# Plain f32 products for the first k and q, shared attention tiles and new step orders in a four-layer graph-attention kernel

**Trace summary.** How to read it: one execution, slowest core, us unless ns; L and a number is a source line. 1 busy time by engine, 2 the same in 40 slices (tenths; PEclk the granted TensorE clock), 3 DMA queues, 4 the chain that set the end, 5 groups by cost and what they waited for, 6 DMA issues and landing times.

```text
span 238.8 us, 8621 instructions; the slowest of 8 cores (234.3 to 238.8 us)
## 1 busy us (share of the span) xinstructions
PE 226.9 (95%) x3386; PEld 207.9 (87%) x3386; DVE 185.5 (78%) x411; ACT 164.3 (69%) x443; POOL 85.9 (36%) x110
## 2 busy tenths in 40 slices
PE   7999999998999999989999999999998999899973
PEld 7999998987998889879899999989887999788962
DVE  2167779966999799968699689778876778799863
ACT  4447545486574589895687979998957584866861
POOL 5030625255361553445012751702223525232430
PEclk9999999999999999999999999999999999999999
DMA  5990442172442001410301001001110110003022
GB/s 139 259 325 33 88 90 71 49 189 76 93 117 74 13 12 59 103 56 3 91 4 44 3 4 44 3 13 34 48 47 1 41 52 27 23 0 125 15 88 88
DMA packets 16567, 15.77 MB, mean 66 GB/s; under 512 B 1936, under 2 KB 12176, under 8 KB 16528
## 3 DMA queue, kind: packets, MB, share of 16 engines
q1 hardware_dynamic: 16528, 15.23, 22.9%
HBM read 9.20 MB, written 2.10 MB: 47 GB/s over the span
## 4 chain that ended last, share of the span: by engine, by line
PE 72%; DVE 8%; DMA 6%; SPq 5%; issue 4%; POOL 2%; ACT 1%; DVEq 0%; POOLq 0%; ACTq 0%
PE banks L1211 12%; PE banks L1212 10%; PE banks L1213 10%; PE banks L1437 6%; PE banks L1277 6%; PE banks L1304 5%; PE banks L1349 5%; PE banks L1332 4%; SPq L663 4%; DMA inv_wide_A<-inv_A 3%; PE banks L1446 2%; PE banks L1431 2%; DMA adj<-adj_dram 2%; PE banks L1425 2%; DVE weights_A L1116 2%
## 5 line engine op out<-in xcount | busy, mean ns | idle before, releaser
L811 ACT ACTIVATE banks<-banks 128x512 f32<-128x512 f32 x64 | 34.2, 585 | 18.0 <-PE banks L1314 17.7
L1088 DVE TENSOR_REDUCE shift_cols_A<-banks 128x4 f32<-128x512 f32 x32 | 20.1, 678 | 6.7 <-PE banks L1277 6.6
L1116 DVE SCALAR_TENSOR_TENSOR weights_B<-adj_t,banks 128x512 f32<-128x512 f32 x32 | 20.3, 682 | 5.4 <-ACT banks L811 5.4
L1116 DVE SCALAR_TENSOR_TENSOR weights_A<-adj_t,banks 128x512 f32<-128x512 f32 x32 | 20.2, 679 | 2.1 <-ACT banks L811 1.8
L1088 DVE TENSOR_REDUCE banks<-banks 128x4 f32<-128x512 f32 x32 | 20.2, 686 | 1.7 <-PE banks L1289 1.7
L734 POOL TENSOR_TENSOR xt_lo<-x_t,xt_hi 128x512 fp32r<-128x512 f32 x8 | 10.2, 1276 | 30.6 <-ACT xt_hi L840 30.6
L1211 PE MATMUL banks<-w_hi_v,xt_hi 128*128 128x256 f32 (+1 forms) x64 | 20.0, 312 | 0.0
L1211 PE MATMUL banks<-w_hi_f,xt_hi 128*128 128x258 f32 x64 | 19.7, 308 | 0.0
L1211 PE MATMUL banks<-xt_hi,w_hi_k 128*128 128x256 f32 x64 | 18.5, 289 | 0.9 <-DVE weights_A L1116 0.9
L1211 PE MATMUL banks<-xt_hi,w_hi_q 128*128 128x256 f32 x64 | 18.9, 296 | 0.0
L1212 PE MATMUL banks<-w_hi_v,xt_lo 128*128 128x256 f32 (+1 forms) x64 | 18.1, 284 | 0.0
(11 more groups left out here) (205 smaller groups left out, 747.9 us busy)
## 6 DMA issues: line engine op xcount, KB each, us to landing
scratch<-weights_dram SPq DMA_DIRECT2D x11, 256.0 KB, 5.8
x_t<-x_t_dram SPq DMA_DIRECT2D x8, 256.0 KB, 3.3
x_in<-x_dram SPq DMA_DIRECT2D x8, 256.0 KB, 4.1
inv_wide_A<-inv_A SPq DMA_DIRECT2D x32, 64.0 KB, 2.0
inv_wide_B<-inv_B SPq DMA_DIRECT2D x28, 64.0 KB, 1.9
out_dram<-scratch SPq DMA_DIRECT2D x7, 256.0 KB, 2.0
adj_t<-adj_t_dram SPq DMA_DIRECT2D x8, 128.0 KB, 6.0
adj<-adj_dram SPq DMA_DIRECT2D x8, 128.0 KB, 3.7
```

The costliest lines, as they stand in the source:

```text
L811: act.activation(bank[TURNED_BANKS[n]][:, :], bank[TURNED_BANKS[n]][:, :], ACT.Exp, scale=-1.0).then_inc(exped[where], 1)
L1088: dve.tensor_reduce(to, bank[NATURAL_BANKS[n]].rearrange("p (u m) -> p u m", u=UNITS), axis=AX.X, op=ALU.min).then_inc(maxed[where], 1)
L1116: dve.scalar_tensor_tensor(weights[where][:, n, :].rearrange(units, h=2), adj_t[:, G.late, :].unsqueeze(1).broadcast_to([P, 2, GROUP * P]) ...
```

**Starting point.**

| | before |
|---|---|
| median of 3 runs | 240.65 us (240.23 to 241.2) |
| the profiled execution: time, span of its slowest core | 240.58 us, 238.8 us |
| spans of the 8 cores | 234.3 to 238.8 us |
| TensorE busy | 226.9 us (95%) |
| VectorE busy | 185.5 us (78%) |
| ScalarE busy | 164.3 us (69%) |
| GpSimd busy | 85.9 us (36%) |
| DMA | 15.77 MB, mean 66 GB/s |

**Task.**

```python
# layer 0 (layer 2 is alike, with another bias and no output projection)
q, k, v = x @ Wq.T + bq, x @ Wk.T + bk, x @ Wv.T + bv        # 8 heads of 32
logits = einsum('bhqd,bhkd->bhqk', q, k) / sqrt(32) + log(clip(adj, 1e-8))
out = einsum('bhqk,bhkd->bhqd', softmax(logits), v)
x = layer_norm(x + out @ Wo.T + bo)
# layer 1 (layer 3 alike)
feat = x @ fc_w.T + fc_b
logits = feat @ q_w + (feat @ k_w).T + (1 - adj) * -1e9
x = softmax(leaky(logits)) @ feat + x
```

**Change tried.** Weights, inv and inv_wide become two tiles that both streams share, chosen by the parity of the group; a step waits for the group that had the tile two groups before (the first two groups of stream B follow groups 6 and 7 of stream A). k and q of group 0 are made from the raw f32 weights and x_t, without splitting, k first; the split weights are still made, for group 1 on. x_t of group 1 goes to a tile of its own (a part of sum_t_2 that is not used so early). All five lists are in another order, the loads of the later layers' weights and of adj and adj_t among them; WARMING, the number of dummy products at the start, goes from 12 to 8, and the dummy products ahead of late steps are moved.

```diff
-WARMING = 12
+WARMING = 8
 ...
     "tensor": [
-        (0, "q", "0", 0, 7), (0, "k", "0", 0, 1), (0, "weight_product", "1", 0, 7), (0, "scores", "A", 0, 0),
+        (0, "k", "0", 0, 1), (0, "q", "0", 0, 0), (0, "weight_product", "1", 0, 6), (0, "scores", "A", 0, 0),
 ...
     "sync": [
-        (0, "load", "x_t", 0), (0, "weight", "q0", 0), (0, "load", "cols", 0), (0, "weight", "k0", 0),
-        (0, "weight", "f3", 0), (0, "weight", "f1_rows", 0), (1, "load", "x_t", 0), (0, "weight", "f1", 0),
-        (0, "weight", "v0", 0), (0, "load", "adj_t", 0), (0, "load", "adj", 0), (0, "weight", "v2", 0),
+        (0, "weight", "k0", 0), (0, "load", "x_t", 0), (0, "weight", "q0", 0), (0, "weight", "f1_rows", 0),
+        (0, "load", "cols", 0), (1, "load", "x_t", 0), (0, "weight", "f3", 0), (0, "weight", "f1", 0),
+        (0, "load", "adj", 0), (0, "weight", "o0", 0), (0, "weight", "v0", 0), (0, "load", "adj_t", 0),
 ...
 WARM = {
-    (3, "turn_p", "3", 0): 2, (5, "mask", "3", 0): 2, (7, "mask", "3", 0): 2,
-    (6, "turn_p", "3", 0): 3,
+    (4, "fc", "3", 0): 1, (7, "mask", "3", 1): 6, (6, "turn_p", "3", 0): 3,
+    (6, "mix", "3", 0): 3,
 }
 ...
+    def former_user(self, stream):
+
+        if self.no >= 2:
+            return stream, self.no - 2
+        return ("A", LAST - 1 + self.no) if stream == "B" else (None, None)
 ...
-        weights = {s: sb(f"weights_{s}", [P, HALF, UNITS * P]) for s in "AB"}
+        weights = [sb(f"weights_{i}", [P, HALF, UNITS * P]) for i in range(2)]
-        inv = {s: sb(f"inv_{s}", [P, P]) for s in "AB"}
-        inv_wide = {s: sb(f"inv_wide_{s}", [P, UNITS, P]) for s in "AB"}
+        inv = [sb(f"inv_{i}", [P, P]) for i in range(2)]
+        inv_wide = [sb(f"inv_wide_{i}", [P, UNITS, P]) for i in range(2)]
 ...
+        def first_input(G):
+
+            return joined(sum_t_2[:, SUMS - 1, :, :]) if G.no == 1 else x_t[:, :]
 ...
                 elif name == "spread":
                     sp.wait_ge(inverted[where], G.no + 1)
-                    G.wait_former(sp, ot_lo_ready if where == "A" else x3_ready, 1, 1)
+                    former, g = G.former_user(where)
+                    if former is not None:
+                        sp.wait_ge(ot_lo_ready if former == "A" else x3_ready, g + 1)
 ...
                     elif name == "weigh":
                         if n == 0:
                             dve.wait_ge(adj_t_landed[G.no], 16)
-                            wait_filled(dve, G, 1, "den", where, 0)
-                            wait_filled(dve, G, 1, "use", where, 0)
+                            former, g = G.former_user(where)
+                            if former is not None:
+                                for reader in (("den", former, 0), ("use", former, 0)):
+                                    dve.wait_ge(filled[BANK[reader, g]], fills.count[reader, g])
 ...
+                if name in ("q", "k") and layer == "0" and G.no == 0:
+                    pe.wait_ge(xt_landed, 16)
+                    pe.wait_ge(raw_landed[name + "0"], 16)
+                    for m, k in itertools.product(range(KT), range(KT)):
+                        last = pe.matmul(to[:, cols(m, GROUP * P)], raw[name + "0"][:, k, cols(m)], x_t[:, cols(k, GROUP * P)],
+                                         start=(k == 0), stop=(k == KT - 1))
+                    return last
                 if name in ("q", "k"):
                     pe.wait_ge(xt_ready[layer], G.no + 1)
```

More of the change, by code:

```diff
@@ L27 @@
 LAST = 7
-WARMING = 12
+WARMING = 8
 ORDER = {
     "tensor": [
[3 rows of a table removed]
[3 rows of a table added]
         (0, "scores_t", "A", 1, 4), (0, "scores_t", "A", 2, 4), (0, "scores_t", "A", 3, 4),
[2 rows of a table removed]
[2 rows of a table added]
         (1, "scores", "A", 1, 0), (1, "scores", "A", 2, 0), (1, "scores", "A", 3, 0), (0, "use", "A", 0, 4),
[1 row of a table removed]
-        (0, "out_proj", "0", 0, 3), (0, "constant_products", "", 0, 7), (2, "scores", "A", 0, 0),
[1 row of a table added]
+        (0, "constant_products", "", 0, 7), (0, "out_proj", "0", 0, 5), (2, "scores", "A", 0, 0),
         (2, "scores", "A", 1, 0), (2, "scores", "A", 2, 0), (2, "scores", "A", 3, 0), (1, "scores_t", "A", 0, 4),
@@ L46 @@
         (2, "scores_t", "A", 3, 4), (2, "scores_t", "A", 4, 4), (1, "den", "A", 0, 0), (1, "use", "A", 0, 1),
[84 rows of a table removed]
-    "vector": [
[13 rows of a table removed]
-        (0, "score_constant", "3", 1), (2, "den", "A", 0), (0, "norm", "", 0), (3, "weigh", "A", 0),
[5 rows of a table removed]
-        (5, "max", "A", 3), (4, "weigh", "A", 1), (4, "weigh", "A", 2), (4, "weigh", "A", 3), (1, "norm", "", 0),
-        (5, "shift", "A", 0), (0, "lo", "soul", 0), (4, "den", "A", 0), (0, "mask", "1", 0), (6, "max", "A", 0),
-        (6, "max", "A", 1), (6, "max", "A", 2), (6, "max", "A", 3), (0, "leak", "1", 0), (0, "minus_pick", "", 0),
[5 rows of a table removed]
-        (3, "norm", "", 0), (1, "leak", "1", 0), (6, "den", "A", 0), (7, "max", "A", 0), (7, "max", "A", 1),
-        (1, "inv", "1", 0), (7, "max", "A", 2), (7, "max", "A", 3), (2, "turn_x", "1", 0), (7, "shift", "A", 0),
-        (4, "out_proj", "0", 0), (6, "scale", "A", 0), (4, "out_proj", "0", 1), (7, "weigh", "A", 0),
-        (1, "mix", "1", 0), (4, "norm", "", 0), (3, "turn_x", "1", 0), (7, "weigh", "A", 1), (7, "weigh", "A", 2),
-        (7, "weigh", "A", 3), (2, "mask", "1", 0), (5, "out_proj", "0", 0), (2, "leak", "1", 0), (7, "den", "A", 0),
-        (0, "max", "B", 0), (0, "max", "B", 1), (0, "max", "B", 2), (0, "max", "B", 3), (2, "inv", "1", 0),
-        (0, "move", "B", 0), (0, "shift", "B", 0), (7, "scale", "A", 0), (3, "mask", "1", 0), (0, "out_col", "", 0),
[3 rows of a table removed]
-        (1, "move", "B", 0), (5, "norm", "", 0), (0, "scale", "B", 0), (6, "out_proj", "0", 1), (1, "shift", "B", 0),
-        (5, "turn_x", "1", 0), (1, "weigh", "B", 0), (1, "weigh", "B", 1), (3, "mix", "1", 0), (1, "weigh", "B", 2),
-        (4, "mask", "1", 0), (7, "out_proj", "0", 0), (1, "weigh", "B", 3), (7, "out_proj", "0", 1),
-        (4, "leak", "1", 0), (6, "norm", "", 0), (7, "norm", "", 0), (5, "mask", "1", 0), (4, "inv", "1", 0),
[6 rows of a table removed]
[83 rows of a table added]
@@ new lines @@
+    "vector": [
+        (0, "unit_mask", "", 0), (0, "lo", "q0", 0), (0, "minus_gamma", "", 0), (0, "lo", "k0", 0),
+        (0, "scale_bias", "q0", 0), (0, "turn_x", "0", 0), (0, "lo", "qk1", 0), (0, "lo", "qk1", 1),
+        (0, "pick", "", 0), (0, "scale_bias", "q2", 0), (0, "max", "A", 0), (0, "max", "A", 1),
+        (0, "unit_mask", "", 1), (0, "max", "A", 2), (0, "offset_col", "", 0), (0, "max", "A", 3),
+        (0, "beta_col", "", 0), (0, "shift", "A", 0), (0, "weigh", "A", 0), (0, "weigh", "A", 1),
[8 rows of a table added]
+        (3, "shift", "A", 0), (1, "scale", "A", 0), (0, "norm", "", 0), (2, "den", "A", 0), (3, "weigh", "A", 0),
[3 rows of a table added]
+        (0, "turn_x", "1", 0), (0, "out_col", "", 0), (4, "max", "A", 3), (4, "shift", "A", 0), (3, "scale", "A", 0),
+        (1, "out_proj", "0", 1), (5, "max", "A", 0), (5, "max", "A", 1), (5, "max", "A", 2), (5, "max", "A", 3),
+        (4, "weigh", "A", 0), (4, "weigh", "A", 1), (4, "weigh", "A", 2), (4, "weigh", "A", 3), (0, "mask", "1", 0),
+        (1, "norm", "", 0), (5, "shift", "A", 0), (4, "den", "A", 0), (0, "leak", "1", 0), (6, "max", "A", 0),
+        (6, "max", "A", 1), (0, "lo", "soul", 0), (6, "max", "A", 2), (2, "out_proj", "0", 0), (0, "inv", "1", 0),
+        (0, "minus_pick", "", 0), (4, "scale", "A", 0), (2, "out_proj", "0", 1), (6, "max", "A", 3),
+        (5, "weigh", "A", 0), (2, "norm", "", 0), (5, "weigh", "A", 1), (1, "turn_x", "1", 0), (0, "lo", "q2", 0),
+        (5, "weigh", "A", 2), (5, "weigh", "A", 3), (3, "out_proj", "0", 0), (6, "shift", "A", 0),
+        (5, "den", "A", 0), (3, "out_proj", "0", 1), (6, "weigh", "A", 0), (6, "weigh", "A", 1), (3, "norm", "", 0),
[3 rows of a table added]
+        (4, "out_proj", "0", 1), (6, "scale", "A", 0), (7, "weigh", "A", 0), (1, "mix", "1", 0), (4, "norm", "", 0),
[7 rows of a table added]
+        (1, "max", "B", 3), (5, "norm", "", 0), (1, "move", "B", 0), (6, "out_proj", "0", 1), (0, "scale", "B", 0),
+        (1, "shift", "B", 0), (5, "turn_x", "1", 0), (6, "norm", "", 0), (1, "weigh", "B", 0), (1, "weigh", "B", 1),
+        (1, "weigh", "B", 2), (3, "mix", "1", 0), (7, "out_proj", "0", 0), (1, "weigh", "B", 3), (4, "mask", "1", 0),
+        (4, "leak", "1", 0), (7, "out_proj", "0", 1), (5, "mask", "1", 0), (1, "den", "B", 0), (7, "norm", "", 0),
[6 rows of a table added]
@@ L199 @@
     "scalar": [
[17 rows of a table removed]
-        (2, "norm", "", 0), (6, "soft", "A", 0), (6, "soft", "A", 1), (0, "turn_p", "1", 0), (6, "soft", "A", 2),
-        (6, "soft", "A", 3), (1, "bias", "1", 0), (1, "fc", "1", 1), (7, "v", "0", 0), (5, "split", "A", 0),
```

(128 more changed lines are left out.)

**Outcome.** Slower: a run takes 6.8% more time than it did.

The change makes the kernel slower: 257.11 us (256.92 to 257.38, 4 runs) against 240.64 us, a ratio of 1.068 with a 95% interval of 1.0653 to 1.0708.

A forecast was written before the change was run, and what follows sets the result against it. The prediction took TensorE, busy for 226.9 of 238.8 us, to bound the kernel. From 240.65 us it took 0.4 us at the start and 1.8 us in the middle, giving 238.4 us, with a range of 235.6 to 241.2 us.

The forecast's parts named there:

- TensorE sets the time: Whole kernel: TensorE is busy for 226.9 of 238.8 us; the rest is the starting wait, small gaps and the last stretch.
- k and q end at 9.9 us, the first scores come 0.2 to 0.6 us sooner: Start: k and q together end at 9.9 us instead of 10.1; first scores, at 11.3 us before, come 0.2 to 0.6 sooner.
- the 7.7 us taken over from the kernel before: Start: the time until which TensorE was assumed to run at half speed, making k and q end at 9.9 us.
- Two tiles take away the waits in the middle, 1.5 to 2 us: Between 20 and 220 us: two shared tiles remove waits for the group just before, winning 1.5 to 2 of some 5 us of gaps.
- the 2.2 us forecast in all: Whole kernel: the forecast gain, 0.4 us at the start and 1.8 us in the middle, nothing in the last stretch.
- No product is saved, so the sum is 240.65 - 0.4 - 1.8 = 238.4 us: Whole kernel: TensorE's products stay, so only 0.4 us at the start and 1.8 us of middle gaps come off 240.65 us.
- The strongest way to a slower time: half speed through k and q, 242.5 us: Start: fewer dummies leave k and q at half speed, ending at 12.1 us, all later 2 us; slower by over 0.5%: 0.20.

**Why the prediction was wrong.**

The main cause of the slower time, 257.11 us where 238.4 us were forecast, is the granted clock of TensorE. The early f32 products for the first k and q brought two to four pairs of cores in every execution to 0.81 of the clock, in the profiled one from about 10 to 171 us. In the same executions the cores that fell took 254.8 us in the mean and the others 236.0 us, and the slowest core is the time. With the f32 products, and the tile for the next x_t that they need, put alone into the kernel before, it took 257.68 us; the changed kernel with these two products in three passes again, and split early, took 240.27 us, as the kernel before, though there TensorE also stood still for 2.31 us ahead of them. It is not the f32 kind as such: the kernel before with its first k and q made twice over in three passes took 260.08 us, with 17 of 20 pairs fallen.

Point by point:

- *TensorE sets the time.* Right, and that is why the clock cost so much: in one execution of the changed kernel with 12 dummies, a core that fell got through 1379 records from 60 to 160 us, and one that didn't through 1506.
- *k and q end at 9.9 us, the first scores come 0.2 to 0.6 us sooner.* The direction was right, the size a little small: f32 records ended at 9.4 us and the scores came 0.74 us sooner. The engine was slow for a shorter time than the 7.7 us taken over from the kernel before: in the changed kernel the second f32 record came 0.42 us behind the first, and from 5.5 us on they came some 0.24 us apart. (That it ran at half speed so early is read from durations alone; the granted clock reads 1.00 there.) An earlier start is not yet a gain: with the f32 products alone in the kernel before, the cores that kept their clock took 239.1 us in the mean, against 237.6 us for the kernel before beside it.
- *Two tiles take away the waits in the middle, 1.5 to 2 us.* Borne out in part, where the clock held. On such a core of the changed kernel with 12 dummies, TensorE was full from 40 to 60 us, and the spreads of 1.93 and 2.94 us had left the chain that ended last; one of 3.17 us, at 74 us, was still in it, as one of 3.28 us was before. The cores of the changed kernel that did not fall took 236.0 us, against 237.0 to 237.6 us for such cores of the kernel before: 1.0 to 1.6 us of the 2.2 us forecast in all. With the first k and q in three passes, split early, TensorE was busy, in the profiled executions, for 2.3 us less in the first 20 us than in the kernel before and for some 1.5 us more from 20 to 160 us, and the kernel took no longer. How much of this is the tiles and how much the new lists, no run separates.
- *No product is saved, so the sum is 240.65 - 0.4 - 1.8 = 238.4 us.* This is the step that failed. It carried over the durations of the old rows, as if what TensorE does at the start could not change the length of what it does later. At 0.81 of the clock, passes of 256 columns came 0.134 us apart and not 0.118 us, for 161 us; the term left out was worth about 19 us (254.8 - 236.0).
- *The strongest way to a slower time: half speed through k and q, 242.5 us.* It named the wrong clock effect. TensorE reached its full rate early enough; its clock then fell to a level between the two that had been thought of.

The Trainium skill, page "TensorE: Matmul & The Clock Gate", section "Seeing it yourself", tells of a peak-current limiter that takes a whole die to 13/16 of the clock once three of its cores run dense matmuls, and says that it depends on the data. The level agrees: 13/16 is 0.8125, and the rows show 0.81. The dependence on data agrees in kind: 13 more dummy products of the identity behind the first k of the kernel before brought none of 16 pairs down. That a current is what is limited, no run here shows. Two things measured here differ, and the measurement decides. It is pairs of cores that fell, not a whole die. And no pair of the kernel before, with TensorE 95% busy, fell in 27 of its 34 executions beside these runs, so dense work on many cores is not by itself enough.

What stays open: why the first microseconds are special. In the kernel before, making k and q of group 4 twice brought down 2 of 20 pairs, no more than without (4 of 28); making those of group 0 twice brought down 17 of 20. The DMA share beside these products was 0.57 and 0.96, so the transfers may be the difference. Holding the transfers beside those of group 0 left 2 of 16, but on another chip and with a pause of 3.55 us behind the products, so the part of the transfers is indicated and not shown. Nor is it settled whether f32 products count for more than three-pass ones: k alone in f32, about 0.3 us longer than in three passes (8 records of 0.215 us against 12 of 0.12 us), was enough for 16 of 24 pairs.

**What to carry to other kernels.**

Look at the granted clock of each core before any other row: a longer busy time with the same instructions can be a clock and not a schedule. A tuned kernel can sit just under such an edge, as this one does; whoever packs its start tighter has to weigh a gain of 1 us against a loss of 16.5 (257.11 - 240.64). Where some cores fall and others don't, the ones that don't are a free control: they show what the change is worth without the clock.

**What the runs showed of the hardware.**

- A third level of the clock beside 1.00 and 0.50 (0.50 stands in the rows of the run with its transfers held, from 15 to 20 us, behind the pause): 0.81, reached at 9.7 to 10.9 us in the changed kernel, while or right after TensorE ran its first real products at the full rate, and kept for 160 to 161 us on every core of the profiled execution. It ended with TensorE still full.
- Pairs of cores fell and rose together; two pairs of one die could differ, 255 against 239 us.
- The kernel before is itself close to the edge, and chips or times differ: beside the runs of this study, on three chips, none of its 28 pairs fell in two sets of executions, 4 of 28 in a third and 6 of 52 in a fourth; the executions in which one fell took 256.9 to 267.5 us. The longest, 267.17 and 267.48 us, had cores with a mean clock of 0.82 over the whole span.
- Dummy products of the identity did not stand for real ones: 3 us of them beside a DMA share of 0.92 left the clock at 1.00.
